# Two engines instead of one copy the counts of the dense sets out of PSUM

### What does this kernel compute?

```python
xn = layernorm(x)
neigh_sum = segment_sum(xn[src], dst, 6250)
neigh_mean = neigh_sum / maximum(degree, 1)
gnn = relu(concat([xn, neigh_mean]) @ W + b); gnn = gnn / norm(gnn)
q, k, v = split(xn @ Wqkv)          # 8 heads of 32; softmax of q over a head, of k over the nodes
mix = layernorm_gamma(((k^T v) applied to q) @ Wout, gamma)
x = x + gnn + mix
t = layernorm(x)
x = x + t + sum over the top 2 of 8 experts: weight * (gelu(t @ w1[e] + b1[e]) @ w2[e] + b2[e])
```

### What was edited?

ScalarE copies only the first half of each group's counts (24 blocks), VectorE the second (25 blocks). The one semaphore `half_evicted` becomes two, one for each half. A multiplication of blocks within the first half waits for ScalarE's alone. On VectorE the copy of a group stands after the one-hots that it makes at the same piece. Ahead of the first copy of a set both engines wait until the set before has been multiplied. ScalarE's rest, and everything after the dense sets, is as before.

```diff
-        half_built, half_evicted = sem("half_built"), sem("half_evicted")
+        half_built = sem("half_built")
+        half_evicted = [sem("half0_evicted"), sem("half1_evicted")]
...
+        def half_of_adj(group, h):
+            return adj3[:, HALF_HI[h].start:HALF_HI[h].stop, group * GROUP_SPAN:(group + 1) * GROUP_SPAN]
+
+        def half_in_bank(q):
+            keys = HALF_KEYS[q % 2].stop - HALF_KEYS[q % 2].start
+            return build[q % BUILD_BUFS][:, 0:keys].rearrange("p (h c) -> p h c", c=GROUP_SPAN)
...
                 for h in (0, 1):
                     q = g * 2 + h
-                    wait(pe, half_evicted, q - BUILD_BUFS + 1)
+                    if q >= BUILD_BUFS:
+                        pe.wait_ge(half_evicted[(q - BUILD_BUFS) % 2], (q - BUILD_BUFS) // 2 + 1)
...
             def multiply(s, chunk):
-                pe.wait_ge(half_evicted, (s + 1) * SET_GROUPS * 2)
+                pe.wait_ge(half_evicted[0], (s + 1) * SET_GROUPS)
+                if chunk.stop > HALF_HI[0].stop:
+                    pe.wait_ge(half_evicted[1], (s + 1) * SET_GROUPS)
...
+            def evict_half(p):
+                g = p.set * SET_GROUPS + p.group
+                act.wait_ge(half_built, g * 2 + 1)
+                if p.group == 0 and p.set:
+                    act.wait_ge(set_summed, p.set)
+                act.activation(half_of_adj(p.group, 0), half_in_bank(g * 2), ACT.Copy).then_inc(half_evicted[0], 1)
+
             def dense(pieces):
                 for p in pieces:
                     if isinstance(p, Build):
-                        for h in (0, 1):
-                            q = (p.set * SET_GROUPS + p.group) * 2 + h
-                            act.wait_ge(half_built, q + 1)
-                            to = adj3[:, HALF_HI[h].start:HALF_HI[h].stop,
-                                      p.group * GROUP_SPAN:(p.group + 1) * GROUP_SPAN]
-                            keys = HALF_KEYS[h].stop - HALF_KEYS[h].start
-                            act.activation(to, build[q % BUILD_BUFS][:, 0:keys].rearrange(
-                                "p (h c) -> p h c", c=GROUP_SPAN), ACT.Copy).then_inc(half_evicted, 1)
+                        evict_half(p)
...
                         if t % DOH_BATCH == 0:
                             make_dense_onehots(t // DOH_BATCH - 1 + dense_lead)
+                        g = p.set * SET_GROUPS + p.group
+                        dve.wait_ge(half_built, g * 2 + 2)
+                        if p.group == 0 and p.set:
+                            dve.wait_ge(set_summed, p.set)
+                        dve.tensor_copy(half_of_adj(p.group, 1), half_in_bank(g * 2 + 1)).then_inc(half_evicted[1], 1)
```

### What does the profiler show before the change?

How to read it: one execution, slowest core, us unless ns; L and a number is a source line. 1 busy time by engine, 2 the same in 40 slices (tenths; PEclk the granted TensorE clock), 3 DMA queues, 4 the chain that set the end, 5 groups by cost and what they waited for, 6 DMA issues and landing times.

```text
span 2430.6 us, 34374 instructions
## 1 busy us (share of the span) xinstructions
PE 1836.4 (76%) x11044; PEld 1436.6 (59%) x11044; DVE 1222.7 (50%) x4533; ACT 684.3 (28%) x1736; POOL 1274.3 (52%) x1310
## 2 busy tenths in 40 slices
PE   0487878788638887778777778877778777777888
PEld 0255545566436666666666666656666666666677
DVE  8332222434235565555565555555555555545576
ACT  6333333323202222222222222222222222222233
POOL 1755655455554655645655645555555555555510
PEclk9889999899878988988998998999999989989999
DMA  7445544344542323323322322322322332332310
GB/s 257 142 140 156 166 143 146 109 123 117 180 127 75 96 79 87 97 73 90 98 83 84 99 76 85 96 85 83 94 87 85 89 98 77 93 89 81 91 42 13
DMA packets 144491, 251.14 MB, mean 103 GB/s; under 512 B 27822, under 2 KB 95838, under 8 KB 144318
## 3 DMA queue, kind: packets, MB, share of 16 engines
q0 software_dynamic: 62352, 170.35, 24.6%
q1 hardware_dynamic: 81966, 78.59, 10.1%
HBM read 216.74 MB, written 32.09 MB: 102 GB/s over the span
## 4 chain that ended last, share of the span: by engine, by line
PE 41%; another core or an unknown queue 25%; DVE 12%; issue 12%; ACT 9%; DMA 1%; POOL 0%; SPq 0%; DVEq 0%; POOLq 0%; ACTq 0%
PE ps_hidden L858 8%; PE ps_expert L869 7%; PE ps_zone L647 3%; PE ps_zone L649 3%; ACT sb_stage L1031 3%; PE ps_proj L825 2%; PE ps_proj L798 2%; PE ps_proj L828 2%; PE ps_hidden L754 2%; PE ps_turned L656 2%; PE ps_zone L690 2%; PE ps_expert L681 2%; PE ps_zone L692 1%; PE ps_proj L754 1%
## 5 line engine op out<-in xcount | busy, mean ns | idle before, releaser
L603 POOL DMA_INDIRECT sb_ring<-xn_table,sb_idx x1299 | 1266.9, 975 | 1051.2 <-PE ps_zone L649 483.7
L1031 ACT ACTIVATE sb_stage<-ps_hidden,sb_b_col 128x128 f32<-128x128 f32 x784 | 241.5, 366 | 891.1 <-remote 493.0
L869 PE MATMUL ps_expert<-sb_arena,sb_stage 128*128 128x256 f32 x1568 | 439.9, 404 | 66.4 <-DVE sb_arena L1523 39.5
L858 PE MATMUL ps_hidden<-sb_arena 128*128 128x128 f32 x3136 | 456.9, 292 | 27.4 <-ACT sb_stage L1031 19.1
L858 PEld LDWEIGHTS ps_hidden<-sb_arena 128*128 128x128 f32 x3136 | 414.6, 205 | 63.4 <-issue 30.7
L647 PE MATMUL ps_zone<-sb_ring,sb_onehot 128*128 128x256 f16 x1299 | 338.0, 288 | 36.9 <-issue 28.7
L1523 DVE SCALAR_TENSOR_TENSOR sb_arena<-ps_expert,sb_small,sb_arena 128x256 f32<-128x256 f32 x392 | 189.0, 482 | 325.5 <-remote 211.0
L869 PEld LDWEIGHTS ps_expert<-sb_arena,sb_stage 128*128 128x128 f32 x1568 | 283.6, 201 | 106.4 <-issue 67.2
L649 PE MATMUL ps_zone<-sb_ring,sb_onehot 128*128 128x257 f16 x1299 | 339.1, 289 | 6.0 <-issue 5.9
L647 PEld LDWEIGHTS ps_zone<-sb_ring,sb_onehot 128*128 128x128 f16 x1299 | 134.4, 103 | 67.3 <-issue 32.6
L649 PEld LDWEIGHTS ps_zone<-sb_ring,sb_onehot 128*128 128x128 f16 x1299 | 133.7, 103 | 59.7 <-issue 16.3
(11 more groups left out here) (175 smaller groups left out, 2268.4 us busy)
## 6 DMA issues: line engine op xcount, KB each, us to landing
sb_ring<-xn_table,sb_idx POOLq DMA_INDIRECT x1299
keys_values<-sb_stage SPq DMA_DIRECT2D x49, 256.0 KB
sb_stage<-keys_values SPq DMA_DIRECT2D x96, 128.0 KB
sb_sums<-x SPq DMA_DIRECT2D x7, 896.0 KB, 11.1
sb_stage<-x SPq DMA_DIRECT2D x49, 128.0 KB
xn_transposed<-sb_stage SPq DMA_DIRECT2D x49, 128.0 KB
sb_arena<-xn_transposed SPq DMA_DIRECT2D x49, 128.0 KB
sb_arena<-x SPq DMA_DIRECT2D x49, 128.0 KB
```

Of the source, the lines that this page charges most:

```text
L603: pool.indirect_dma_start(ring3[:, place, 0:2 * D], None, table, bass.IndirectOffsetOnAxis(tile_idx, 0)).then_inc(signal, 16)
L858: mm = pe.matmul(hidden[e % 2][:, j * P:(j + 1) * P], w1_sb[:, e, c, j * P:(j + 1) * P], halves(tokens_t[b % 2])[:, c, :], start=c == 0, s ...
L869: mm = pe.matmul(expert[e % 2][:, 0:D], halves(act_h[e % len(act_h)])[:, c, :], w2_sb[:, e, c, :], start=c == 0, stop=c == KC - 1, skip_gr ...
L1031: ins = act.activation(halves(act_h[e % len(act_h)])[:, j, :], hidden[e % 2][:, j * P:(j + 1) * P], ACT.Gelu, bias=b1_col[:, e * KC + j:e ...
```

### How fast was the old version?

| | before |
|---|---|
| median of 3 runs | 2445.09 us (2432.7 to 2447.86) |
| profiled execution, its own time | 2432.49 us |
| its span | 2430.6 us |
| TensorE matmul busy | 1836.4 us (76%) |
| VectorE busy | 1222.7 us (50%) |
| ScalarE busy | 684.3 us (28%) |
| GpSimd busy | 1274.3 us (52%) |
| granted TensorE clock, mean | 0.913 |

### Did it help?

New time over old: 1.0077, so slower.

| | before | after |
|---|---|---|
| median of 24 runs each, side by side | 2444.31 us | 2461.97 us |
| ratio, 95% interval | | 1.0077 (1.0054 to 1.0100) |
| profiled execution, its own time | 2432.49 us | 2459.87 us |
| its span | 2430.6 us | 2457.9 us |
| granted TensorE clock, mean | 0.913 | 0.905 |

The kernel is slower by 0.77%, some 18 us. On another chip, where both kernels are quicker (2388.56 us before), the ratio was 1.008 (1.0043 to 1.0118).

A forecast was written before the change was run, and what follows sets the result against it. TensorE was taken as busiest from 66 to 650 us, its waits for ScalarE's copies, 24.1 us, as the most to regain. 12 us gained against 10 us given back: 2445 - 2 = 2443 us, between 2425 and 2463.

The forecast's parts named there:

- 12 us gained: Group builds: halves copied side by side and first multiplications needing only ScalarE's half save half of TensorE's 24.1 us waits.
- 10 us given back: Group builds: VectorE's copy behind 1.71 us of one-hots and, in the second half, its wait for keys, together 10 us.
- The size of the copy: VectorE's copy of its half of each group: about 0.43 us, 132 times, 57 us more on VectorE.
- The wait for the keys to land: Second half of the stage: VectorE's copies stand behind this wait, 28.8 us in all; part of the 10 us.
- The slower side: Group builds: TensorE takes over landing wait and 0.9 us per pair, 2527 us; 2470 possible; slower by over 1%: 0.12.

### Why was the prediction wrong?

It forecast 2443 us and no change that counts, as the sum of 12 us gained and 10 us given back. Measured were 2462 us and a ratio of 1.0077 (1.0054 to 1.0100), some 18 us slower: just inside the stated range of 2425 to 2463 us, but a loss clear of the noise where a small gain was forecast. The main cause: in the later half of the dense sets TensorE waits in the middle of its builds for VectorE's copy, which stands in VectorE's own sequence behind one-hots and other work. These waits are 18.0 us there, and 16.4 us in a second profile; the kernel before has none. TensorE's idle time in that stage grew from 40.1 to 54.6 us (in a second profile of each kernel, on two other chips, it was 36.6 and 50.9 us), and its idle time just ahead of builds from 19.6 to 38.7 us. With ScalarE copying both halves again in that stage alone, the kernel took 1.0014 (0.9980 to 1.0048) of the time before.

- The size of the copy was right: 0.43 us forecast for VectorE, 0.44 us measured; 57 us of work forecast, 37.8 + 19.4 = 57.2 us measured (VectorE's busy time grew by less, 47.9 us, as instructions that follow each other closely overlap in the trace).
- The gain from copying the halves side by side, 12 us, was too large. TensorE's waits for ScalarE ahead of the multiplications, 9.0 us before, shrank to 2.8 us, at most 6 us; in a second profile of each kernel they were 6.0 and 5.6 us. Its waits for ScalarE inside the builds did not shrink: in the later stage they were 1.9 + 5.2 = 7.1 us before and 7.4 + 1.6 = 9.0 us after, 6.2 us of these in a single wait at the start of a set.
- The failed step is the term for VectorE's order and its wait for the keys, "10 us given back". The mechanism was named, a copy that stands behind 1.71 us of one-hots with only three banks to build into, but its 10 us were not worked out from any row. The waits for VectorE's copy alone are 30.4 us over both halves of the dense sets, 18.0 us of them in the later one. With the copy moved ahead of the one-hots they fell to 7.7 us in the later stage, and the kernel took 1.0031 (1.0005 to 1.0057): this order alone is some 0.46 of the 0.77 points, with intervals that just touch. The Trainium skill states in "PSUM — Partial Sum Buffer", section "Engine vs sequencer instructions", that the queues of ScalarE and VectorE are strictly first in, first out; the trace agrees, with a copy whose input is complete at 593.58 us and which starts at 595.75 us, right behind a one-hot of the gathered tiles, a shift of keys and 1.70 us of one-hots of the groups.
- The builds ahead of the keys and those beside them were priced alike. In the earlier ones idle time ahead of builds grew as well (from 12.7 to 20.3 us between 140 us and the start of the keys), but TensorE's other waits, for the keys and values of each block above all (17.8 to 11.6 us), shrank by as much: 61.1 us of idle time in all before, 60.9 us after. That the delay is slack there is argued from this one pair; in the second pair of profiles, on two chips, the same stretch has 53.6 and 62.0 us. What the runs show is that a kernel with only the 69 earlier groups split took 1.0014 (0.9980 to 1.0048): no loss that can be told from zero, though one of half the size isn't ruled out by the time alone.
- The wait for the keys to land, blamed for a part, was at most a small one. With VectorE's shift of the keys put behind the copies the idle time ahead of builds stayed at 39.1 us, with 15.3 us of waits for VectorE's copy instead of 18.0 us. That kernel took 1.0134 (1.0103 to 1.0166); why it was slower still stays open.
- The slower side was worked out as an upper bound of 2527 us from 2.57 us against 1.68 us for each pair of groups, as if VectorE's time were the pace of the builds. It isn't: with nearly the same load on VectorE, 99.8 us of the stage, made by a fill that nobody waits for, the stage took 204.4 us (207.2 and 205.3 us in the kernel before) and the idle time was 39.3 us. In this stage it matters when the copy is done, more than how busy its engine is.

What stays open: about 0.3 points are left with the copy first. TensorE still waits 7.7 us for VectorE and 12.2 us for ScalarE ahead of its builds there, 10.8 us of the latter in two single waits. The rest may also be VectorE's work as such: an addition of 0.42 us at each group, which nobody waits for, took 1.0077 (1.0047 to 1.0107) and 1.0047 (1.0022 to 1.0072) on two chips, a fill of 0.38 us took 1.0040 (1.0005 to 1.0075). No trace here places that time.

### What carries over to other kernels?

Before a copy out of PSUM is given to a second engine, look at what stands ahead of it in that engine's program and starts from the same event; put the copy that frees a bank first and the work for later behind it. The price need not be the same in every stage, so price it stage by stage: here 69 groups were split at no cost that could be told from zero, and the 63 beside the keys made most of the loss by the middle values. An engine's added work can cost a little even where nobody waits for it. Compare idle time by what follows it, and in more than one profile, since the length of a stage also moves with the granted clock.

### What did the runs show of the hardware?

- VectorE copies 275 float32 columns from PSUM to float16 in 440 ns; ScalarE took 425 ns for the same in the kernel before (means of 88 copies each). So neither is much the quicker place for such a copy. The Trainium skill's table in "VectorE: DVE Perf Modes", section "The TRN2 errata — SBUF-src ops pay a fixed extra latency per instruction", has 120 cycles and one for each column at 0.96 GHz for a copy from PSUM, by which an estimate is 411 ns; the trace has 440 ns, and the measurement decides.
- A float32 addition of 128x256 with two inputs in SBUF on VectorE, 132 times, went with longer gathers on GpSimd: 1059 ns against 1026 to 1033 ns in three other kernels on one chip, and 1048 against 1031 ns on another. A fill went with 1040 ns, the copies from PSUM with 1025 and 1023 ns. As a stand-in for load on VectorE the addition may bring a cost of its own.
- TensorE's busy time in the stage of the keys, for the same matmuls, moves roughly with the clock: 164.4 us at a mean granted clock of 0.91, 167.1 us at 0.90, 171.3 us at 0.88 and 173.3 us at 0.87.
